# First loads issued from two engines, the third tile's norm on its own, and the turns placed inside the patch embedding

## What was changed

The loads are issued by SyncE and ScalarE in turn, in pieces; the second tile's patches come in two pieces, the x weights in four with a semaphore each, and SyncE issues the last small load, and the expert weights after it, only when all x weights have landed. ScalarE makes the x weights' high parts in four pieces; VectorE makes the low part of the k piece and of the third tile, GpSimd the others. ScalarE writes the bias rows of tiles 2 to 4 and GpSimd adds them. The third tile gets a third bank, its norm isn't interleaved with the fourth's, and the turns of tiles 0 and 1 stand in the middle of the embeddings of tiles 3 and 4. The turned copies are merged over the three parts and one is cut at the half of the images. `kv(3)` stands ahead of `outer(1)`.

```diff
-XW_COLUMNS = [(0, 0, D), (D, D + MAIN, TAIL), (D + TAIL, D, MAIN), (2 * D, 2 * D, D + EXPERTS)]
-XW_SPLITS = [(0, 2 * D), (2 * D, D + EXPERTS)]
+XW_COLUMNS = [(D + TAIL, D, MAIN), (D, D + MAIN, TAIL), (0, 0, D), (2 * D, 2 * D, D + EXPERTS)]
+XW_SPLITS = [(D + TAIL, MAIN), (MAIN, 2 * TAIL), (0, MAIN), (2 * D, D + EXPERTS)]
...
-BASE_COLS = COLS["base"][0] + 2 * D
+BASE_COLS = COLS["base"][0] + D
+THIRD_COLS = COLS["base"][0] + 4 * D
...
+PIECES = (2, 2, 1, 1, 1)
...
         def _(sp):
...
-            load_patch_w(0)
-            load_first_patches(0)
-            load_patch_w(1)
-            load_first_patches(1)
-            load_small(0, BASE_COLS, s_first)
-            load_patches(1)
-            load_patches(2)
-            load_small(BASE_COLS, FIRST_COLS, s_second)
-            load_patches(3)
-            for to, at, n in XW_COLUMNS:
-                sp.dma_start(xw_raw[:, :, to:to + n], x_w[:, :, at:at + n]).then_inc(s_xw, 16)
-            load_patches(4)
-            load_small(FIRST_COLS, SMALL_COLS, s_small)
+            load_patch_w(sp, 0)
+            load_patch_w(sp, 1)
+            load_patches(sp, 1, 0)
+            load_patches(sp, 2)
+            load_patches(sp, 3)
+            load_xw(sp, 3)
+            for i in range(len(XW_COLUMNS)):
+                sp.wait_ge(s_xw[i], 16)
+            load_small(sp, FIRST_COLS, SMALL_COLS, s_small)
...
+        embed_bank = [0, 1, 4, 0, 1]
...
             def turn(t):
...
-                pe.wait_ge(s_tok_lo, t + 1)
+                if t == 2:
+                    pe.wait_ge(s_tok_lo_2, 1)
+                else:
+                    pe.wait_ge(s_tok_lo, t if t > 2 else t + 1)
...
             def qk(j):
-                pe.wait_ge(s_xT, 3 if j == 0 else NT)
+                pe.wait_ge(s_xT, 2 if j == 0 else NT)
                 if j == 0:
+                    pe.wait_ge(s_xT_half, 1)
+                    pe.wait_ge(s_h, 3)
                     pe.wait_ge(s_xw_hi, 1)
-                    pe.wait_ge(s_xw_lo, 1)
-                    pe.wait_ge(s_xw_lo_1, 1)
+                    pe.wait_ge(s_k_lo, 1)
...
             def kv(p):
                 if p == 0:
-                    pe.wait_ge(s_xw_hi, 2)
+                    pe.wait_ge(s_xw_hi, 4)
                     pe.wait_ge(s_xw_lo, 3)
...
             embed(2)
-            embed(3)
+            embed(3, range(0, 3))
             turn(0)
-            embed(4)
+            embed(3, range(3, PATCH_K))
+            embed(4, range(0, 3))
             turn(1)
+            embed(4, range(3, PATCH_K))
             turn(2)
...
             qk(1)
+            kv(3)
             outer(1)
-            kv(3)
...
+                    def images(first, end, k, w):
+                        return act.activation(x1T[:, :, first:end, 0:TOK],
+                                              turned[:, :, k:k + w].rearrange("p i (m t) -> p i m t", t=TOK), ACT.Copy)
+
+                    if first < HALF_I < end:
+                        early = (HALF_I - first) * TOK
+                        images(first, HALF_I, k, early).then_inc(s_xT_half, 1)
+                        last = images(HALF_I, end, k + early, w - early)
...
+            load_patches(act, 0, 0)
+            load_small(act, 0, BASE_COLS, s_first)
+            load_patches(act, 0, 1)
+            load_patches(act, 1, 1)
+            load_small(act, BASE_COLS, THIRD_COLS, s_second)
+            load_xw(act, 0)
+            load_xw(act, 1)
+            load_small(act, THIRD_COLS, FIRST_COLS, s_third)
+            load_xw(act, 2)
+            load_patches(act, 4)
             act.wait_ge(s_idle, 1)
             act.activation(sig_g[:, 0, 0:1], idle[:, 0:1], ACT.Sigmoid)
+            act.wait_ge(s_first, 16)
+            for t in range(2, NT):
+                act.activation(bias_rows[:, t - 2, :], col("b"), ACT.Copy,
+                               scale=col("token_is_patch")[:, t:t + 1]).then_inc(s_bias_rows, 1)
             high_of(0)
...
+            high_xw(0)
+            high_xw(1)
             high_of(1)
             take_xT(0)
             high_of(2)
+            high_xw(2)
             take_xT(1)
             take_xT(2)
+            high_xw(3)
...
             root_of(0)
+            base_of(2)
             root_of(1)
             low_tok(0)
+            base_of(3)
             root_of(2)
-            pool.wait_ge(s_xw_hi, 1)
-            low_xw(*XW_SPLITS[0], 0)
             low_tok(1)
+            low_xw(1)
             root_of(3)
-            low_tok(2)
+            low_xw(2)
+            base_of(4)
+            low_tok(3)
             root_of(4)
-            pool.wait_ge(s_xw_hi, 2)
-            low_xw(*XW_SPLITS[1], 0)
-            low_tok(3)
-            low_xw(*XW_SPLITS[1], 1)
+            low_xw(3)
             low_tok(4)
...
             base_of(0)
+            norm(embedded, new=0)
             base_of(1)
-            norm(embedded, new=0)
-            base_of(2)
             norm(embedded, new=1, old=0)
-            base_of(3)
             norm(embedded, new=2, old=1)
-            base_of(4)
-            norm(embedded, new=3, old=2)
-            low_xw_1()
+            norm(embedded, old=2)
+            low_k()
+            low_tok_2()
+            norm(embedded, new=3)
             norm(embedded, new=4, old=3)
             norm(embedded, old=4)
```

More of the change, by code:

```diff
@@ L163, in tower @@
         stats = sb("stats", [128, 2, 6])
+        bias_rows = sb("bias_rows", [128, 3, D])
         mean_var = sb("mean_var", [128, 2 * NT, 2])
@@ L233, in tower @@
         split_f = split_tok[:, :, :].bitcast(f32)
[L235 to L239, removed]
+        s_patch = [[sem(f"s_patch{t}_{i}") for i in range(pieces)] for t, pieces in enumerate(PIECES)]
+        s_patch_w = [sem(f"s_patch_w{i}") for i in range(PIECES[0])]
+        s_first, s_second, s_third, s_small = sem("s_first"), sem("s_second"), sem("s_third"), sem("s_small")
+        s_xw = [sem(f"s_xw{i}") for i in range(len(XW_COLUMNS))]
+        s_down_b = sem("s_down_b")
         s_idle = sem("s_idle")
@@ L243, in tower @@
         s_moe_hi, s_moe_lo = sem("s_moe_hi"), sem("s_moe_lo")
-        s_xw_hi, s_xw_lo, s_xw_lo_1 = sem("s_xw_hi"), sem("s_xw_lo"), sem("s_xw_lo_1")
+        s_xw_hi, s_xw_lo, s_k_lo = sem("s_xw_hi"), sem("s_xw_lo"), sem("s_k_lo")
         s_c_rows, s_c_dram = sem("s_c_rows"), sem("s_c_dram")
@@ L247, in tower @@
         s_zero = sem("s_zero")
-        s_base = sem("s_base")
+        s_base, s_base_pool, s_bias_rows = sem("s_base"), sem("s_base_pool"), sem("s_bias_rows")
         s_embed = sem("s_embed")
@@ L252, in tower @@
         s_normed = sem("s_normed")
-        s_tok_hi, s_tok_lo = sem("s_tok_hi"), sem("s_tok_lo")
+        s_tok_hi, s_tok_lo, s_tok_lo_2 = sem("s_tok_hi"), sem("s_tok_lo"), sem("s_tok_lo_2")
         s_turned = sem("s_turned")
-        s_xT = sem("s_xT")
+        s_xT, s_xT_half = sem("s_xT"), sem("s_xT_half")
         s_qk, s_k_tail, s_laid = sem("s_qk"), sem("s_k_tail"), sem("s_laid")
@@ L277, in tower, with load_small, load_patches, load_patch_w @@
         block = ctx.enter_context(nc.Block())
+        def load_small(queue, a, b, sem_):
+            queue.dma_start(small_sb[:, a:b], small[:, a:b]).then_inc(sem_, 16)
+        def load_patches(queue, t, i=0):
+            a, n = TILES[t]
+            w = PATCH_K * n // PIECES[t]
+            a = PATCH_K * a + w * i
+            queue.dma_start(patch_sb[:, a:a + w], patches[:, a:a + w]).then_inc(s_patch[t][i], 16)
+        def load_patch_w(queue, i):
+            w = PATCH_K * D // PIECES[0]
+            queue.dma_start(patch_sb[:, PATCH_K * T + w * i:PATCH_K * T + w * (i + 1)],
+                            patch_w_in[:, w * i:w * (i + 1)]).then_inc(s_patch_w[i], 16)
@@ L280, in _, with load_xw @@
+        def load_xw(queue, i):
+            to, at, n = XW_COLUMNS[i]
+            queue.dma_start(xw_raw[:, :, to:to + n], x_w[:, :, at:at + n]).then_inc(s_xw[i], 16)
         @block.sync
         def _(sp):
[L282 to L299, removed]
-            load_patch_w(0)
@@ L385, in x_weights, with embed @@
                 return [xw_hi[:, i, a:b] for i in range(2)], [xw_lo[:, i, a:b] for i in range(2)]
-            def embed(t):
+            def embed(t, ks=range(PATCH_K)):
                 a, n = TILES[t]
[L390 to L393, removed]
+                per = PATCH_K // PIECES[t]
+                if t >= 3 and ks[0] == 0:
+                    pe.wait_ge(s_h, t - 2)
                 tile = patch_sb[:, PATCH_K * a:PATCH_K * (a + n)].rearrange("p (k t) -> p k t", k=PATCH_K)
[L395 to L399, removed]
+                for k in ks:
+                    if k % per == 0:
+                        if t == 0:
+                            pe.wait_ge(s_patch_w[k // per], 16)
+                        pe.wait_ge(s_patch[t][k // per], 16)
+                    last = pe.matmul(ps[0:n, embed_bank[t], 0:D], tile[:, k, :], patch_w[:, k, :],
                                      start=(k == 0), stop=(k == PATCH_K - 1))
```

(88 more changed lines are left out.)

## What the kernel has to compute

```python
patches = im.reshape(B, C, gh, ph, gw, pw).transpose(0, 2, 4, 1, 3, 5).reshape(B, gh * gw, C * ph * pw)
embeds = jnp.einsum('bsp,pd->bsd', patches, W) + b + pos
h = jnp.concatenate((cls_tok, embeds), axis=1)
...
q, k, v = (layernorm(h) @ w_qkv.T) split into 12 heads of 16
q, k = q / sum|q| over tokens, k / sum|k| over tokens
h = h + (q @ (k.T @ v)) @ w_proj.T + b_proj
...
h = h + moe(layernorm(h))      # top 4 of 16 experts in 2 of 4 groups, and a shared expert
```

## Where the time went without the edit

| what | value |
|---|---|
| median of 3 runs | 121.91 us (121.69 to 122.1) |
| profiled execution | 120.63 us, its span 118.8 us |
| TensorE busy | 109.9 us (92%) |
| GpSimd busy | 65.7 us (55%) |
| VectorE busy | 61.9 us (52%) |
| ScalarE busy | 45.3 us (38%) |
| TensorE's share of the chain that ended last | 74% |
| HBM read | 13.01 MB |

### One profiled run, no edit

How to read it: one execution, slowest core, us unless ns; L and a number is a source line. 1 busy time by engine, 2 the same in 40 slices (tenths; PEclk the granted TensorE clock), 3 DMA queues, 4 the chain that set the end, 5 groups by cost and what they waited for, 6 DMA issues and landing times.

```text
span 118.8 us, 2261 instructions
## 1 busy us (share of the span) xinstructions
PE 109.9 (92%) x758; PEld 100.8 (85%) x758; DVE 61.9 (52%) x194; ACT 45.3 (38%) x113; POOL 65.7 (55%) x106
## 2 busy tenths in 40 slices
PE   6969986998999999999998989999999999999990
PEld 2649965987899798888987979999999999999980
DVE  0046999527701496698469493527333333333821
ACT  4000654654475305455657558315313131111100
POOL 8101686509599434444444896399994949423000
PEclk9999999999999999999999999999999999999999
DMA  3999999300006650000006000377895000000005
GB/s 95 321 372 360 403 384 358 158 4 3 0 8 186 177 170 0 6 0 0 0 0 177 0 8 10 116 246 253 238 254 125 0 0 0 0 6 0 0 0 153
DMA packets 6940, 13.63 MB, mean 115 GB/s; under 512 B 1377, under 2 KB 3330, under 8 KB 6802
## 3 DMA queue, kind: packets, MB, share of 16 engines
q1 hardware_dynamic: 6930, 13.50, 35.4%
HBM read 13.01 MB, written 0.49 MB: 114 GB/s over the span
## 4 chain that ended last, share of the span: by engine, by line
PE 74%; DVE 9%; DMA 5%; issue 4%; POOL 2%; ACT 2%; SPq 2%; DVEq 0%; POOLq 0%; ACTq 0%
PE ps L374 34%; PE ps L581 19%; PE ps L399 7%; PE ps L479 5%; DMA patch_sb<-in_patches 5%; PE ps L461 4%; PE ps L415 2%; PE ps L496 2%; DVE h_tok L1039 1%; DVE stats L988 1%; DVE choice L1150 1%; ACT sig_g L728 1%; DVE marked L1178 1%; SPq L293 1%; SPq L298 1%
## 5 line engine op out<-in xcount | busy, mean ns | idle before, releaser
L374 PE MATMUL ps<-x1T,moe_hi 128*128 128x256 f32 (+3 forms) x168 | 40.8, 311 | 1.3 <-DVE wide L1116 0.9
L374 PE MATMUL ps<-x1T,moe_lo 128*128 128x256 f32 (+3 forms) x112 | 32.5, 298 | 0.0
L374 PEld LDWEIGHTS ps<-x1T,moe_hi 128*128 128x128 f32 (+1 forms) x168 | 28.2, 185 | 2.6 <-issue 1.9
L1116 DVE SCALAR_TENSOR_TENSOR wide<-ps,small_sb,sig_g 128x256 f32<-128x256 f32 (+3 forms) x28 | 14.5, 523 | 26.9 <-ACT sig_g L728 26.9
L728 ACT ACTIVATE sig_g<-ps,small_sb 128x256 f32<-128x256 f32 (+3 forms) x28 | 14.2, 506 | 30.6 <-PE ps L374 30.5
L581 PE MATMUL ps<-patch_sb,hid 128*128 128x192 f32 (+3 forms) x140 | 24.7, 326 | 0.0
L581 PEld LDWEIGHTS ps<-patch_sb,hid 128*128 128x128 f32 (+3 forms) x140 | 22.1, 182 | 0.2
L828 POOL TENSOR_TENSOR moe_lo<-moe_raw,moe_hi 128x512 fp32r<-128x512 f32 (+1 forms) x14 | 17.2, 1237 | 9.1 <-ACT moe_hi L695 9.0
L374 PEld LDWEIGHTS ps<-x1T,moe_lo 128*128 128x128 f32 (+1 forms) x112 | 20.7, 185 | 0.1
L841 POOL TENSOR_TENSOR root<-root,half_power 128x1 f32<-128x1 f32 (+1 forms) x10 | 5.5, 551 | 14.4 <-DVE root L1000 14.4
L399 PEld LDWEIGHTS ps<-patch_sb 128*128 128x128 f32 (+1 forms) x60 | 10.2, 194 | 2.8 <-DMA patch_sb<-in_patches 1.3
(11 more groups left out here) (101 smaller groups left out, 156.4 us busy)
## 6 DMA issues: line engine op xcount, KB each, us to landing
moe_raw<-in_moe_w SPq DMA_DIRECT2D x7, 512.0 KB, 3.8
patch_sb<-in_down_w SPq DMA_DIRECT2D x1, 1344.0 KB, 6.0
patch_sb<-in_patches SPq DMA_DIRECT2D x3, 384.0 KB, 6.0
patch_sb<-in_patch_w SPq DMA_DIRECT2D x2, 288.0 KB, 3.4
patch_sb<-c_dram SPq DMA_DIRECT2D x2, 222.0 KB, 3.1
xw_hi<-c_dram SPq DMA_DIRECT2D x2, 222.0 KB, 4.1
c_own<-c_dram SPq DMA_DIRECT2D x2, 222.0 KB, 5.1
small_sb<-in_small SPq DMA_DIRECT2D x1, 422.5 KB, 6.2
```

The lines of the kernel that those rows point to most:

```text
L374: last = pe.matmul(o, a, b, start=(i == 0), stop=(i == len(terms) - 1))
L1116: dve.scalar_tensor_tensor(out=prod[0:r, u % T_SLOTS, 0:n], in0=ps[0:r, u % 2, 0:n], scalar=col("gate_b")[0:r, m:m + 1], in1=sig_g[0:r, u ...
```

## Measured

New time over old: 1.0413, so slower.

The changed kernel takes 127.62 us (median of 4 executions, 125.77 to 128.18) against 121.8 us before: the ratio is 1.0413, with a 95% interval of 1.0236 to 1.059. The change made the kernel slower. The executions of the changed kernel differ among themselves, and the one profiled, 127.96 us, is one of the longer; the ratio leaves disturbed executions out.

A forecast was written before the change was run, and what follows sets the result against it. TensorE was taken to set the pace in the first 30 us, standing still at five places; gains of 2.0, 1.2 and 1.0 us (4.2) less 1.4 us of new waits give 2.8 us, so 119.1 us, range 117.8 to 120.7.

The forecast's parts named there:

- new waits of about 1.4 us: First turn waits for GpSimd's low half, first key/value product for its last x-weights piece; about 1.4 us set against the gain.
- The other wait that it named: First turn, now mid fourth tile, waits for a low half GpSimd makes behind more work; part of about 1.4 us.
- 1.26 us of waiting for loads: First tile's embedding: 12 products take 3.30 us but need 2.04; 1.26 us read as waiting for the second half's loads.
- About 2.0 us back from the loads: Start: two issuing engines, x weights behind patches, bring second halves and second tile earlier; about 2.0 of 2.31 us back.
- The 1.05 us ahead of the second tile: TensorE's wait for the second tile's patches, 1.05 us, part of the 2.31 us the loads were to shorten.
- contrary case: Loads: second queue only shares full engines, ScalarE issues behind table load, masks late; about 122.8 us; chance of slower 0.08.
- A gap of 1.14 us: Between second q/k product's end (27.51 us) and outer product (28.65): fourth key/value product, 1.08 us, fills it, 1.0 us gained.
- the separate norm and the halved copy: Third tile: norm alone removes the 0.84 us split wait, merged, halved copy halves the 0.83 us; 1.2 us gained.
- From the fifth key/value product on: After 30 us nothing is touched but its start; the rest of the gain should be kept, 2.8 us.

## Afterwards

### Why the prediction was wrong

The prediction was 119.1 us, faster, in a range of 117.8 to 120.7; measured were 127.62 us and a ratio of 1.0413.

**The main cause is the new order on GpSimd.** In the changed program GpSimd makes the low part of the x weights' last piece behind the fourth tile's low part and the fifth tile's inverse root, and adds the fifth tile's bias behind two other pieces. So the first key/value product waits for a chain through VectorE, ScalarE and back: 3.99 us, with the data of the piece ready 4.6 us before GpSimd starts on it (21.37 against 25.95 us). With these three operations (the last piece, the fifth tile's inverse root and its bias addition) moved forward in GpSimd's program, and nothing else, the kernel took 121.91 us and the ratio fell from 1.0413 to 1.0107; that is three quarters of the loss (3.06 points of 4.13, the interval of the first ratio being wide, 1.0236 to 1.059). With ten warming products instead of seven (products on idle data that TensorE runs ahead of the embedding), where the executions agree better, the same moves took the ratio from 1.0391 to 1.0047. With the moves made and the loads of the kernel before put back as well it took 120.47 us, ratio 0.9993: putting the loads back gave the rest, and no gain was left over. With the old loads alone the ratio stayed at 1.0416 (125.36 us): the first key/value product came 2.75 us sooner than in the profiled execution of the change, but the pause ahead of it stayed at 3.99 us, and the way from there to the first outer product took 6.18 us, against 3.38 before the change. Moving only one or two of the three operations gained nothing either (1.0438 and 1.0465): the wait moved to the turns of the fourth and fifth tile.

**The step that failed most: new waits of about 1.4 us.** The prediction named the right wait, the first key/value product on GpSimd's last piece of the x weights, and sized it from nothing in the rows. Measured, the way from the first q/k product to the first key/value product grew by 4.12 us. (The other wait that it named, of the first turn for GpSimd's low half, was small: none in the profiled execution of the change, 0.26 to 0.36 us in five profiles of its variants.) It also had no term for what a pause does to TensorE's clock: behind the pause the granted clock was 0.5 from 26 to 32 us, products of 384 columns took 0.52 to 0.67 us instead of 0.33 to 0.42, and the way to the first outer product grew by another 2.49 us. The Trainium skill, page "TensorE: Matmul & The Clock Gate", Part 1, describes the two levels, 1.2 and 2.4 GHz, with the lower one after idling; the clock rows agree (0.50 and 1.00).

**A pause read where there was next to none.** The prediction took the first tile's 3.30 us, against 2.04 us for 12 products at the later pace, as 1.26 us of waiting for loads. In the trace of the kernel before, TensorE stands still for some 0.1 us at most among those 12 products (from 6.1 to 6.5 us it is busy for 0.29 us); the first six weight loads take 1.70 us and the next six 0.95 us. About 1 us of the 1.26 was TensorE still at half rate (six such products take 2.26 us at half rate and 1.21 us at full rate in the later runs), not a wait for loads.

**About 2.0 us back from the loads.** Nothing came back. Issued at the same time or sooner, through two queues, the first half of the patch weights lands 4.2 us after its issue instead of 2.9, the first tile's first patches 4.3 us instead of 2.9 and its second 6.0 us instead of 4.1, and the first embedding product starts at 5.21 us instead of 4.24; over the first 10 us the transfers move 291 GB/s against 277. So it looks as if the later pieces took their share ahead of the first; whether the second queue does it or the new order of the pieces was not separated. The Trainium skill, page "DMA: Bandwidth & Descriptors", section "Issuing engines are not separate DMA queues", says that such transfers run on the same 16 engines and interleave; the landing times agree. The 1.05 us ahead of the second tile are gone, but a wait for the first tile's second half stands in their place: 0.33 us in the profiled execution of the change, where the products ahead of it ran at half rate, and 0.90 to 1.43 us in five profiles of its variants in which they ran at or near full rate. In these five the third tile's addition came at 12.48 to 12.89 us (12.79 before the change, 15.04 in the profiled execution of the change), and with the old loads put back at 11.99 and 12.30 us. So of the 2.25 us lost up to there in the profiled execution most is half rate, which lasted until 12 us, and the loads cost under 1 us. The prediction's contrary case had the sharing in it, but put the loss on a late table load and late masks, and neither showed: the table load ran at 6.87 us behind ScalarE's issues, and the attention's masks, issued by 15.84 us and landing within 5.6 us, are first read at 33.76 us.

**A gap of 1.14 us that was 0.43.** The prediction took the time from 27.51 us to the second outer product at 28.65 us as idle, to be filled with the fourth key/value product for 1.0 us. But 27.51 us is only where the chain that ended last leaves TensorE; in the kernel before, its last q/k products run until 28.21 us:

```profile
27.91 0.30 PE L374 MATMUL ps<-x1T,xw_lo 128*128 128x304 f32 x1
28.65 0.66 PE L461 MATMUL ps<-kv_tok 37*128 37x128 f32 x8 [0.43 <-ACT wide L701]
```

After the change the way from the first outer product to the fifth key/value product is 0.53 us shorter.

**Steps that held.** From the third tile's addition to the first q/k product the separate norm and the halved copy saved 1.06 us, for 1.2 us forecast. From the fifth key/value product on next to nothing changed: 87.36 against 87.23 us. A price was left out: with GpSimd's order and the loads both mended, the q/k products start 1.58 us earlier than before the change and the outer products 0.50 us later. In that run the fourth tile's addition on VectorE, now behind the third tile's separate norm and two low parts, comes at 16.75 us against 14.78 before the change, with its products done before 15.5 us. VectorE then reaches the fifth tile's rows and then the q/k sums late, and the copies that ScalarE makes after them hold TensorE. Two of VectorE's small operations ahead of those rows also took 0.68 and 0.82 us, instead of 0.20 and 0.16 before the change, while GpSimd made low parts of the x weights (before the change it was the writing of the fourth tile's rows that took long, 1.12 us instead of 0.38). Which of the two spends the gain was not isolated: the run with the norm joined (123.83 us, against 124.72 with it separate, both with ten warming products) still had GpSimd's order against it. So why no gain is left when both losses are mended stays open.

### What to carry to other kernels

Where an engine's program is reordered, follow it as a queue: for every operation ask when its own input is ready and what stands ahead of it, and move forward what waits for nothing; a chain that hops between three engines is as late as its worst place, so freeing one or two of three links showed nothing here. A pause of TensorE is to be priced with the products behind it: here the way behind 4 us of waiting grew by 1.6 to 2.8 us more in three profiles. Issuing loads from a second engine need not bring the first pieces sooner: here they landed 1.0 to 1.5 us later.

### What was not expected of the hardware

- In the profiled execution of the changed kernel the embedding ran at half rate until about 12 us (six products in 2.26 us, against 1.21 us with ten warming products) while the granted clock in the rows reads 1.00. Product times showed it, the clock row did not. Three more executions of near kernels with a pause of 0.7 to 0.8 us at the same place showed either rate: 2.26, 1.21 and 1.21 us.
- The clock also fell in a run without one long pause: with one operation moved on GpSimd, pauses of 0.44, 0.97, 1.42, 0.36 and 0.38 us between 21 and 28.5 us were followed by a granted clock of 0.58; with three moved, pauses of at most 0.6 us behind the first q/k product left it at 1.00, and so did one of 2.35 us in the run with the third tile's norm joined.
- A VectorE operation with two inputs in SBUF stretched while GpSimd worked: with the three moves a 128x1 multiplication took 0.82 us instead of 0.16, at the time of GpSimd's two subtractions. The Trainium skill, page "SBUF — State Buffer", section "Who interferes with whom", says that such an instruction contends with a GpSimd instruction that reads SBUF; this row agrees.
